# A shorter second group norm, its products ahead of time, and one DMA moved up in a two-block kernel

**Trace summary.** The page is one execution under the profiler, slowest core; times in us unless marked ns, Lnnn a source line. Parts: engine busy times, 40 slices in busy tenths (PEclk is TensorE's granted clock), DMA queues, the critical chain, the costliest instruction groups (busy, mean ns, idle before and its releaser), DMA issues.

```text
span 308.5 us, 8141 instructions
## 1 busy us (share of the span) xinstructions
PE 246.4 (80%) x3337; PEld 145.8 (47%) x3342; DVE 237.5 (77%) x444; ACT 214.3 (69%) x393; POOL 196.4 (64%) x174
## 2 busy tenths in 40 slices
PE   3965774889799799799799799795972698979983
PEld 1442251464465455455455554563611245555662
DVE  3997979688998998998996896895867574422784
ACT  4766785699699689689688788593723366755390
POOL 8907888889989889889849727329085862000053
PEclk9995899899999999999999999998996599999999
DMA  7201022023031031031041033100000026455016
GB/s 245 67 0 55 16 78 62 0 62 78 2 102 36 2 97 45 3 102 36 2 104 36 0 100 83 29 2 3 0 2 0 1 50 149 128 140 146 12 50 222
DMA packets 32576, 18.14 MB, mean 59 GB/s; under 512 B 21084, under 2 KB 29596, under 8 KB 32540
## 3 DMA queue, kind: packets, MB, share of 16 engines
q1 hardware_dynamic: 32540, 17.63, 21.1%
HBM read 8.18 MB, written 5.77 MB: 45 GB/s over the span
## 4 chain that ended last, share of the span: by engine, by line
DVE 41%; PE 32%; ACT 11%; issue 6%; DMA 4%; POOL 3%; SPq 1%; DVEq 0%; ACTq 0%
PE PS L1181 29%; DVE t_sb L934 5%; DVE nmax L949 5%; DVE og L909 5%; DVE S_sb L953 4%; ACT u_sb L619 3%; DVE sums L870 3%; DVE gn_part L1018 2%; DVE Z L1171 2%; DVE PP L914 2%; ACT t_sb L633 2%; DMA k_dram<-og 2%; DMA x_tok<-in_x 1%; DVE xT L899 1%; DMA PP<-u_sb 1%
## 5 line engine op out<-in xcount | busy, mean ns | idle before, releaser
L1181 PE MATMUL PS<-znT,A_bd 128*128 128x512 f16 x192 | 49.1, 402 | 14.2 <-DVE t_sb L934 12.2
L440 POOL TENSOR_TENSOR S_sb<-S_sb,rden 128x512 f32<-128x512 f32 x32 | 35.5, 1132 | 24.3 <-DVE rden L889 24.3
L934 DVE TENSOR_TENSOR t_sb<-PS,t_sb 128x512 f16<-128x512 f32 x64 | 41.0, 685 | 10.7 <-ACT t_sb L633 10.7
L633 ACT CAST t_sb<-PS 128x512 f16<-128x512 f32 x64 | 36.3, 611 | 16.0 <-PE PS L1181 14.9
L446 POOL TENSOR_TENSOR PP<-S_sb,PP 128x512 f16<-128x512 f32 x32 | 36.5, 1159 | 6.5 <-ACT PP L627 6.5
L1181 PEld LDWEIGHTS PS<-znT,A_bd 128*128 128x128 f16 x192 | 17.6, 102 | 44.6 <-DVE t_sb L934 25.0
L1181 PEld LDWEIGHTS PS<-PP,Z 128*128 128x128 f16 x512 | 29.3, 114 | 12.9 <-issue 12.0
L619 ACT COPY u_sb<-PS 128x512 f32<-128x512 f32 x64 | 32.7, 613 | 1.7 <-PE PS L1181 1.7
L1181 PE MATMUL PS<-zbd,t_sb 128*128 128x64 f16 x768 | 26.6, 193 | 7.5 <-DVE t_sb L934 4.9
L1181 PE MATMUL PS<-PP,Z 128*128 128x128 f16 x512 | 31.4, 220 | 0.7 <-DVE S_sb L953 0.7
L1181 PEld LDWEIGHTS PS<-zbd,t_sb 128*128 128x128 f16 x768 | 23.8, 98 | 15.8 <-DVE S_sb L953 7.0
(11 more groups left out here) (204 smaller groups left out, 515.6 us busy)
## 6 DMA issues: line engine op xcount, KB each, us to landing
Z<-zn_dram SPq DMA_DIRECT2D x64, 64.0 KB, 2.9
x_tok<-in_x SPq DMA_DIRECT2D x4, 512.0 KB, 5.8
zn_dram<-zn_tok SPq DMA_DIRECT2D x8, 256.0 KB, 2.0
zbd<-znT SPq DMA_DIRECT2D x32, 64.0 KB, 2.0
out_x<-u_sb SPq DMA_DIRECT2D x4, 512.0 KB, 3.2
k_dram<-og SPq DMA_DIRECT2D x3, 512.0 KB, 4.6
th<-k_dram SPq DMA_DIRECT2D x12, 128.0 KB, 2.8
PP<-u_sb SPq DMA_DIRECT2D x8, 128.0 KB, 2.7
```

Source lines behind the costliest of these rows:

```text
L440: nc.gpsimd.tensor_tensor(P, P, bcast(rden[:, 32 * k:32 * k + 32], 2, N), ALU.mult).then_inc(p_nrm, 1)
L633: nc.scalar.copy(t_sb[:, HI, :, h], bank_tg(h)[:, :].rearrange("p (q i) -> p q i", i=N)).then_inc(t_hi, 1)
L934: nc.vector.tensor_tensor(t_sb[:, LO, :, h], bank_tg(h)[:, :].rearrange("p (q i) -> p q i", i=N), t_sb[:, HI, :, h], ALU.subtract).then_in ...
L1181: return nc.tensor.matmul(o, l, r, start=start, stop=stop)
```

**Timings so far.**

| | before |
|---|---|
| time, median of 3 runs | 309.21 us (308.65 to 311.91) |
| time of the profiled execution | 310.55 us |
| its span | 308.5 us |
| PE / PEld busy | 246.4 us (80%) / 145.8 us (47%) |
| DVE / ACT / POOL busy | 237.5 us (77%) / 214.3 us (69%) / 196.4 us (64%) |
| chain that ended last | DVE 41%, PE 32%, ACT 11%, issue 6%, DMA 4%, POOL 3% |
| PE busy, granted clock, 231 to 234 us | 0.08 us of 3.00, 0.99 |
| PE busy, granted clock, 234 to 238 us | 2.17 us of 4.00, 0.50 |
| PE busy, granted clock, 238 to 241 us | 0.00 us of 3.00, 0.50 |
| PE busy, granted clock, 241 to 245 us | 3.43 us of 4.00, 0.50 |
| PE busy, granted clock, 245 to 249 us | 3.74 us of 4.00, 0.68 |
| PE busy, granted clock, 249 to 254 us | 4.83 us of 5.00, 1.00 |

**Reference program.**

```python
x = x + L0(group_norm(x))      # row attention with LayerNorm, softmax and a sigmoid gate
x = x + L1(group_norm(x))      # below
def group_norm(v):             # 32 groups of one channel each: mean and variance over H and W
    m = mean(v, (1, 2)); s = var(v, (1, 2))
    return (v - m) / sqrt(s + 1e-5)
def L1(z):
    zn = sparse_norm(z)        # alpha * (z - mean) * rsqrt(var + 1e-5) + beta over everything
    a = sigmoid(zn @ W_ga + b_ga) * (zn @ W_la + b_la)
    b = sigmoid(zn @ W_gb + b_gb) * (zn @ W_lb + b_lb)
    k = einsum('bitc,bjtc->bijc', a, b)
    return sigmoid(zn @ W_go + b_go) * (sparse_norm(k) @ W_lo + b_lo)
```

**Change tried.** Six things change together. The sums of the first seven slices are added up early (g2_pt), multiplied with chsum, and the last slice's sums are accumulated in the same PSUM by a second product. The scale is made of sqrt(1/(v + eps)) times a power -1/2 on GpSimd, with the products by alpha and by the mean made ahead. The high half of group 0 is written by ScalarE straight from x1; VectorE makes its f32 values and low half in two pieces. The bias products of the first six tiles stand ahead of the projections. The first two tiles of group 2 go ahead of the first triangle product and of its copies. The DMAs of the third group's b are issued ahead of the loads of k of group 0.

```diff
             k_store(sp, 0)
+            bbd_load(2)
             k_load(sp, 0)
-            bbd_load(2)
             k_store(sp, 1)
...
         def z1_low(engine, ops, g, done):
-            halves = 2 if g == 0 else 1
-            for k in range(halves):
-                fs = slice(A4 // halves * k, A4 // halves * (k + 1))
-                engine.wait_ge(z1_h, g + k + 1 + (g > 0))
...
+            engine.wait_ge(z1_h, g + 2)
+            ops.tensor_tensor(z1[LO][:, :, 4 * g:4 * g + 4], z1f[g % 2], z1[HI][:, :, 4 * g:4 * g + 4],
+                              ALU.subtract).then_inc(done, 1)
...
-            pool.wait_ge(g2_ok, 15)
+            pool.wait_ge(g2_ok, 8)
+            nc.gpsimd.tensor_tensor(col[:, KS:KS + 1], col[:, RV:RV + 1], minus_half[:, 0:1], ALU.pow).then_inc(rsq, 1)
+            pool.wait_ge(g2_ok, 10)
             z1_norm(pool, nc.gpsimd, 1, z1_m[1])
...
-            act.wait_ge(g2_ok, 12)
-            nc.scalar.activation(g2[:, 6], g2[:, 5], ACT.Sqrt).then_inc(rsq, 1)
+            act.wait_ge(g2_ok, 5)
+            nc.scalar.activation(g2[:, 6], g2[:, 7], ACT.Sqrt).then_inc(rsq_v, 1)
             nc.scalar.activation(scrap[:, 0:1], minus_half[:, 0:1], ACT.Tanh)
...
-            z1_high(0)
...
+            act.wait_ge(g2_ok, 10)
+            for k in range(2):
+                fs = slice(4 * k, 4 * k + 4)
+                for n in range(4):
+                    last = nc.scalar.activation(z1[HI][:, fs, n], x1_fbn[:, fs, :, n], ACT.Identity,
+                                                bias=g2[:, 11, n:n + 1], scale=g2[:, 10, n:n + 1])
+                last.then_inc(z1_h, 1)
...
             gates(1)
+            gates(2, range(2))
             k_copies(0)
-            gates(2)
+            gates(2, range(2, A4))
...
+            if j == NS + 1:
+                dve.wait_ge(x1_st, 2 * (NS - 1))
+                nc.vector.tensor_reduce(g2[:, 0:2], st1[:, :, 0:NS - 1].rearrange("p k s n -> p k n s"),
+                                        op=ALU.add, axis=AX.X).then_inc(g2_pt, 1)
...
-            dve.wait_ge(x1_st, 2 * NS)
-            step(1, nc.vector.tensor_reduce(g2[:, 0:2], st1[:, :, :, :].rearrange("p k s n -> p k n s"),
-                                            op=ALU.add, axis=AX.X))
...
-            step(10, nc.vector.tensor_scalar(col[:, RV:RV + 1], PS[1][:, 0:1], EPS, None, ALU.add))
-            step(11, nc.vector.reciprocal(col[:, T0:T0 + 1], col[:, RV:RV + 1]))
-            step(12, nc.vector.tensor_scalar(g2[:, 5], g2[:, 7], col[:, T0:T0 + 1], None, ALU.mult))
+            dve.wait_ge(rsq_v, 1)
+            nc.vector.tensor_scalar(g2[:, 1], g2[:, 6], col[:, Ain:Ain + 1], None, ALU.mult).then_inc(g2_mg, 1)
+            dve.wait_ge(g2_mg, 1)
+            nc.vector.scalar_tensor_tensor(out=g2[:, 3], in0=g2[:, 2], scalar=-1.0, in1=g2[:, 1],
+                                           op0=ALU.mult, op1=ALU.mult).then_inc(g2_mg, 1)
+            dve.wait_ge(g2_mm, 4)
+            step(8, nc.vector.tensor_scalar(col[:, RV:RV + 1], PS[4][:, 0:1], EPS, None, ALU.add))
+
             dve.wait_ge(rsq, 2)
-            step(13, nc.vector.tensor_scalar(g2[:, 10], g2[:, 6], col[:, Ain:Ain + 1], None, ALU.mult))
-            step(14, nc.vector.scalar_tensor_tensor(out=g2[:, 4], in0=g2[:, 2], scalar=-1.0, in1=g2[:, 10],
-                                                    op0=ALU.mult, op1=ALU.mult))
-            step(15, nc.vector.tensor_scalar(g2[:, 11], g2[:, 4], col[:, Bin:Bin + 1], None, ALU.add))
-            z1_norm(dve, nc.vector, 0, z1_m[0])
-            z1_low(dve, nc.vector, 0, z1_l[0])
+            dve.wait_ge(g2_mg, 2)
+            nc.vector.tensor_scalar(g2[:, 10], g2[:, 1], col[:, KS:KS + 1], None, ALU.mult).then_inc(g2_ok, 1)
+            step(10, nc.vector.tensor_scalar(g2[:, 11], g2[:, 3], col[:, KS:KS + 1], col[:, Bin:Bin + 1],
+                                             ALU.mult, ALU.add))
+            for k in range(2):
+                z1_norm(dve, nc.vector, 0, z1_m[0], slice(4 * k, 4 * k + 4))
+                dve.wait_ge(z1_m[0], 4 * k + 4)
+                dve.wait_ge(z1_h, k + 1)
+                fs = slice(4 * k, 4 * k + 4)
+                nc.vector.tensor_tensor(z1[LO][:, fs, 0:4], z1f[0][:, fs], z1[HI][:, fs, 0:4],
+                                        ALU.subtract).then_inc(z1_l[0], 1)
...
-            pe.wait_ge(g2_ok, 1)
-            mm(PS[0][:, 0:2 * N], chsum[:, :], g2[:, 0:2].rearrange("p k n -> p (k n)")).then_inc(g2_mm, 1)
-            pe.wait_ge(g2_ok, 8)
-            mm(PS[1][:, 0:1], allsum[:, 0], col[:, V:V + 1]).then_inc(g2_mm, 1)
...
-                        if phase == 0 and i + 2 < 4 * A4:
+                        if phase == 0 and 4 <= i < 4 * A4 - 2:
                             bias1(i + 2)
                             bias1(i + 3)
...
-            bias1(0)
-            bias1(1)
+            pe.wait_ge(g2_pt, 1)
+            mm(PS[3][:, 0:2 * N], chsum[:, :], g2[:, 0:2].rearrange("p k n -> p (k n)"), True, False).then_inc(g2_mm, 1)
+            pe.wait_ge(wprep2, WPREP2)
+            for i in range(3):
+                bias1(i)
+            pe.wait_ge(x1_st, 2 * NS)
+            mm(PS[3][:, 0:2 * N], chsum[:, :], st1[:, :, NS - 1], False, True).then_inc(g2_mm, 1)
+            mm(PS[4][:, 8:9], Wlo_bd[:, :, :].rearrange("p e d -> p (e d)"), ones_col[:, :]).then_inc(g2_mm, 1)
+            for i in range(3, 6):
+                bias1(i)
+            pe.wait_ge(g2_ok, 7)
+            mm(PS[4][:, 0:1], allsum[:, 0], col[:, V:V + 1]).then_inc(g2_mm, 1)
             project(0)
             project(1)
+            project(2, (0,))
             triangle(0)
-            project(2)
+            project(2, (2, 4, 6))
```

More of the change, by code:

```diff
@@ L232, in build @@
         g2_ok = sem("g2_ok")
+        g2_pt = sem("g2_pt")
+        g2_mg = sem("g2_mg")
+        rsq_v = sem("rsq_v")
         g2_mm = sem("g2_mm")
@@ L477, in pool_period, with z1_norm @@
                 pool_ln_front(pool, j + 3, 1 - par)
-        def z1_norm(engine, ops, g, done):
+        x1_fbn = xT[:, :].rearrange("p (b n f) -> p f b n", f=A4, n=N)
+        def z1_norm(engine, ops, g, done, fs=slice(0, A4)):
             for n in range(4 * g, 4 * g + 4):
-                ops.tensor_scalar(z1f[g % 2][:, :, n % 4], xT[:, :].rearrange("p (b n f) -> p f b n", f=A4, n=N)[:, :, :, n],
+                ops.tensor_scalar(z1f[g % 2][:, fs, n % 4], x1_fbn[:, fs, :, n],
                                   g2[:, 10, n:n + 1], g2[:, 11, n:n + 1], ALU.mult, ALU.add).then_inc(done, 1)
         def z1_low(engine, ops, g, done):
-            halves = 2 if g == 0 else 1
-            for k in range(halves):
-                fs = slice(A4 // halves * k, A4 // halves * (k + 1))
-                engine.wait_ge(z1_h, g + k + 1 + (g > 0))
-                ops.tensor_tensor(z1[LO][:, fs, 4 * g:4 * g + 4], z1f[g % 2][:, fs], z1[HI][:, fs, 4 * g:4 * g + 4],
-                                  ALU.subtract).then_inc(done, 1)
+            engine.wait_ge(z1_h, g + 2)
+            ops.tensor_tensor(z1[LO][:, :, 4 * g:4 * g + 4], z1f[g % 2], z1[HI][:, :, 4 * g:4 * g + 4],
+                              ALU.subtract).then_inc(done, 1)
         def pool_clear2():
@@ L757, in _, with gates @@
             nc.scalar.activation(sqx[:, :], xT[:, (NS - 1) * COLS:], ACT.Square).then_inc(x1_sq, 1)
-            act.wait_ge(g2_ok, 12)
-            nc.scalar.activation(g2[:, 6], g2[:, 5], ACT.Sqrt).then_inc(rsq, 1)
+            act.wait_ge(g2_ok, 5)
+            nc.scalar.activation(g2[:, 6], g2[:, 7], ACT.Sqrt).then_inc(rsq_v, 1)
             nc.scalar.activation(scrap[:, 0:1], minus_half[:, 0:1], ACT.Tanh)
             def z1_high(g):
[L765 to L772, removed]
-            z1_high(0)
-            def gates(g):
-                for f in range(A4):
+                act.wait_ge(z1_m[1], 4 * g)
+                nc.scalar.copy(z1[HI][:, :, 4 * g:4 * g + 4], z1f[g % 2]).then_inc(z1_h, 1)
+            act.wait_ge(g2_ok, 10)
[5 more added lines that the diff above has]
+                last.then_inc(z1_h, 1)
+            def gates(g, fs=range(A4)):
+                for f in fs:
                     if A4 * g + f in (2, 6, 13):
@@ L814, in _ @@
             k_copies(2)
-            act.wait_ge(g2_ok, 9)
+            act.wait_ge(g2_ok, 14)
             def out_gates(js):
@@ L1088, in step @@
                 dve.wait_ge(g2_ok, n)
-            dve.wait_ge(x1_st, 2 * NS)
-            step(1, nc.vector.tensor_reduce(g2[:, 0:2], st1[:, :, :, :].rearrange("p k s n -> p k n s"),
-                                            op=ALU.add, axis=AX.X))
[L1092 to L1095, removed]
+            dve.wait_ge(g2_mm, 2)
+            mean, mean_sq = PS[3][:, 0:N], PS[3][:, N:2 * N]
+            step(1, nc.vector.tensor_copy(g2[:, 2], mean))
+            step(2, nc.vector.tensor_tensor(g2[:, 4], g2[:, 2], g2[:, 2], ALU.mult))
             nc.vector.scalar_tensor_tensor(out=g2[:, 5], in0=mean_sq, scalar=EPS, in1=g2[:, 4],
@@ L1099, in _ @@
```

(26 more changed lines are left out.)

**After the run.** Run time went down by 1.1%.

The changed kernel took 306.62 us in the median of four runs (306.08 to 307.20), beside 310.56 us for the kernel before in the same series; the ratio is 0.989 (95% interval 0.984 to 0.994). Two further series of the same kernel gave 0.986 (0.980 to 0.991) and 0.987 (0.982 to 0.992). So it is 3.4 to 4.4 us faster, where 5.0 us were forecast, a ratio of 0.984. The ratios compare only executions in the faster of two states of the chip, so they are not the quotients of these medians. The time of the profiled execution is 306.67 us.

The account below looks back on a forecast made before the run. Around the change one chain runs over one engine at a time, with TensorE mostly idle and returning at half clock. Projections 3.1 us ahead and 1.9 off the b wait: 309.2 - 3.1 - 1.9 = 304.2 us, range 302.3 to 306.9.

Parts of the forecast that it names:

- the 2.0 us for letting ScalarE write the high half of group 0 straight from x1: Norm, group 0: VectorE's 2.40 us scaling plus a 0.57 cast become four ScalarE operations, estimated 0.25 us each: -2.0 us.
- then run at the same pace: Projections: once 3.1 us ahead, they proceed at the pace they had before.
- The sentence that VectorE would make the low half as slowly as before: Group 0: VectorE's low half stays as slow, but two pairs need no bias behind them; another 0.6 us counted.
- The sums of the first seven slices added up early: Norm: the 0.58 us sum over slices is replaced by accumulation on TensorE, -0.6 us.
- The power on GpSimd: Norm, reciprocal to scales: GpSimd power of 0.56 us and two VectorE steps, about 1.25 instead of 1.5 us, -0.3.
- The variance product behind three bias products: TensorE in the norm: the variance product queues behind three bias products at half clock, a loss of 0.4 us.
- the first product starts: First projection product: starts about 2.5 us earlier, by the norm and high-half terms less the variance product's delay.
- The bias products ahead: First projections: two pairs need no bias behind them any more, counted as another 0.6 us with the unchanged low half.
- The new order around group 2: First triangle product and tiles of group 2: the prediction counted nothing for their order.
- The DMAs of b: Later TensorE wait of 2.25 us for block-form b: DMAs ahead of k's loads go out about two microseconds sooner, -1.9.
- The way in which it could have failed: TensorE stays at half clock five more tile pairs, about 1.1 us each, giving about 309.7 us; no separate chance given.

**Why the prediction was right in direction and too large in size.**

The prediction put the projections 3.1 us ahead and took 1.9 us off a later wait for a DMA: 309.2 - 3.1 - 1.9 = 304.2 us. Measured were 306.62 us, near the upper end of its range, and over three series ratios of 0.989, 0.986 and 0.987, which is 3.4 to 4.4 us instead of 5.0. The direction held, and so did the two places where it looked for the gain; the largest term of the first was wrong. Stretches are given from the start of VectorE's last operation on x1 (the x1 step), since profiles of one kernel differ ahead of it.

**The main cause of the gain** is that both things the third group's triangle product waits for come sooner: its projections, whose last group starts 34.4 to 34.6 us after the x1 step instead of 36.8 to 37.8, and the DMAs of its b, for which TensorE had waited 1.2 to 2.25 us. That product starts 35.7 to 35.9 us after the x1 step instead of 39.4 to 41.4. Neither part gives much alone: with the DMAs alone moved the kernel took 0.996 of the time before, with everything else but that 0.996, together 0.986 to 0.989.

**The step that failed** is the 2.0 us for letting ScalarE write the high half of group 0 straight from x1, with the sentence that the projections "then run at the same pace". Each of ScalarE's operations on 128 elements was priced at 0.25 us; the trace has 0.53. So between the scales and the first product 0.83 us were gained (3.11 to 2.28) and not 2.0, as the first products of before and of the changed kernel show:

```profile
241.44 1.14 PE L1181 MATMUL PS<-W_p,t_sb 64*128 64x256 f16 x6 [3.58 <-ACT t_sb L772]
```

```profile
240.22 0.61 PE L1197 MATMUL PS<-W_p,t_sb 64*128 64x256 f16 x4 [3.67 <-ACT t_sb L776]
```

And even that lead was lost behind it. With the old way of making the high half put back alone, the first product came 0.6 to 0.8 us later, but the third triangle product came 35.68 us after the x1 step, and the kernel took 0.987 of the time before, as the changed one does. The reason is a chain over the other engines. VectorE now has eight short scalings of about 0.5 us where it had four of 0.6, and is busy 3.96 of 4 us just then. GpSimd scales group 2 only behind VectorE's low half and is done 15.8 us after the x1 step, against 13.8 in the old way. ScalarE's cast of that group waits 1.04 us for it, and the tanh behind the cast, VectorE's product behind the tanh and TensorE's next bias product follow late. By then TensorE, 0.4 us ahead of the old way two pairs of tiles before, is 0.2 us behind it. The sentence that VectorE would make the low half as slowly as before was in the prediction; that the later groups hang on the low half was not drawn from it.

The operation's price has a large fixed part. With the same eight operations on neighbouring elements each took 0.40 us, with GpSimd out of the way 0.51. The Trainium skill, "ScalarE: Activation LUTs", section "What ACT_TABLE_LOAD costs", gives 186 ns plus 0.833 ns per element, and 93 ns for each per-partition operand; for 128 elements with two such operands an estimate from that page is 479 ns, and the trace agrees with 480 ns for neighbouring elements. The 607 ns that it shows for the strided read are above that; both are durations of single operations, which overlap.

**Steps that held or came out better.**

- The sums of the first seven slices added up early: 0.6 us were forecast. From the x1 step to the mean it is 2.64 instead of 3.61 us in the first profile of before, so 0.97. In its other two profiles it was 3.38, so 0.74; in the first one TensorE's product there ran at the half clock already, 0.60 us instead of 0.38.
- The power on GpSimd: 0.3 forecast, 0.38 measured (1.36 instead of 1.74 us from the variance to the scaling), with the power itself at 0.56 us as assumed.
- The variance product behind three bias products: 0.4 us of loss forecast, none measured. The clock was still full when the three bias products began; they took 1.03 us and were done 0.25 us before VectorE was (235.66 against 235.91 us).
- By these and the high half the first product starts 8.0 to 8.3 us after the x1 step instead of 10.2 to 10.4, 2.1 us sooner on the mean of three profiles, where 2.5 were forecast.
- The bias products ahead: 0.6 us forecast with the low half. Taken out alone they cost 1.0 us on the way to the third triangle product and brought the ratio to 0.991. Two pairs at half clock are 2 x 1.04 us, and half of it shows.
- The new order around group 2: counted as nothing, worth 0.6 to 0.8 us on that way, since TensorE does a pair of tiles where it had waited up to 0.99 us for a DMA.

By these, the last projections come 2.6 us sooner on the mean of three profiles (2.3 without the first of before) where 3.1 were forecast, with a different make-up: 1.0 from the bias products, about 0.7 from the order, none from the high half, and the 0.6 to 0.9 left for sums and power together, which were not tried apart. That the sum came as near as it did is luck: bias products and order gave 1.1 us more than was counted for them, in place of part of the 2.0 us.

**The DMAs of b**: 1.9 us forecast of a wait of 2.25. The wait does go. From the last group of projections to the triangle product it is 1.4 us in the changed kernel, and 3.7, 2.6 and 3.2 us in the three profiles of before, so 1.8 us on the mean; but 2.25 us was the longest wait of the three, the others are 1.19 and 1.73. And the loads of k, which now go out behind b, are issued in 3.4 to 3.6 us instead of 2.5, and TensorE waits for them 0.6 us in two of three profiles. With the store of k of group 1 put ahead of these loads (0.990), or with b's DMAs issued by GpSimd (0.986), a wait came up at another place.

**The way in which it could have failed**, a longer half clock, did not come about. With useless products that kept TensorE at full clock until about 242.3 us, the third triangle product came at 35.84 us after the x1 step, the same as without: TensorE's clock was not what that stretch waited for.

The stretches account for the times. By the means of three profiles the way to the third triangle product is 4.4 us shorter (40.28 to 35.86), and about 0.3 us are lost behind it (36.39 against 36.06, without the third profile of before), so about 4.1 us; the three series give 3.4 to 4.4 us, with intervals of 1.5 us to either side. What stays open is how much of that is chance of the profiles: against the second one of before alone (39.39) the same sum is 3.2 us.

**What to carry to other kernels.**

Where an operation waits for two chains, price both and take the later one at each step: two halves of a change that gave 1.1 to 1.3 us each alone gave 3.4 to 4.4 us together. Splitting an operation into pieces to start the next engine sooner pays the fixed part once for each piece, so price the pieces from a row of that size, and ask which engine becomes full and what hangs on it. Before a wait from a single profile goes into a sum, take a second profile of the same kernel: here it was 2.25, 1.19 and 1.73 us.

**What the runs showed of the hardware.**

- An operation of ScalarE on 128 elements with scale and bias per partition took 0.53 us when each element was 512 bytes from the next, and 0.40 us on neighbours; a cast of 512 neighbouring elements takes 0.57 us.
- VectorE's scaling of 128 elements took 0.54 us beside GpSimd's scaling of the same tile, and 0.36 us without it. The Trainium skill, "SBUF — State Buffer", section "Who interferes with whom", says that the two engines share a port pair for which such operations can contend; the trace agrees for VectorE, and GpSimd's four took 3.52 instead of 4.10 us when moved out of the way.
- The same code got TensorE's full clock back 16.5, 13.5 and 13.7 us after the last x1 step in three executions; in the first of them the last projections came 0.9 to 1.0 us later.
- Four loads of k behind a single store were issued in 2.52 us, and in 3.4 to 3.6 us right behind b's four DMAs; b's four took 2.41 us ahead of them and 3.3 to 4.0 us right behind them. So whichever four came second took longer. Later loads of k in the changed kernel, behind a single store, took 2.5 to 3.4 us.
